# Loads and layer norms placed earlier, and buffers moved, in an attention and mixture-of-experts block

### Which function is being tuned?

```python
xn = layernorm(x)                                   # x: 8 x 4096 x 1024, float32
# attention, one head as wide as the model
q, k, v = xn @ wq.T, xn @ wk.T, xn @ wv.T
q, k = rotary(q), rotary(k)
att = softmax(q @ k.T / 32) @ v @ wo.T
# two shared experts (together 1024 hidden units)
sh = down_s(silu(xn @ wg_s) * (xn @ wu_s))
# 16 routed experts (256 hidden units), top 2 by softmax(xn @ router_w)
ro = sum over the 2 chosen e of comb[e] * down_e(silu(xn @ wg_e) * (xn @ wu_e))
out = x + att + sh + ro
```

### Which lines change?

The three `x` buffers, the two `xr` buffers, the rotary tables, the rotary products `rt`, the query ring `q`, the gathered tokens `xg`, `y` and the down weights `wdx` get other offsets. The fourth x tile of the prologue uses the space of `xr0`, so all four load at once, and the first `xr` load waits for the fourth norm. The three constants are issued by ScalarE instead of SyncE, and ScalarE does one square root of a constant before anything else. Layer norm of the next token tile stands ahead of stages 0 and 3 instead of 2 and 4, its transposes behind stages 1, 2, 4 and 5 instead of 3 to 6. SyncE's order in the first stage is another: the next x loads stand at the end of a token tile. The first two rotary tables are issued inside the first stage, the first three query loads ahead of the last query store, and the first loads of the routed stage in another order.

```diff
+            + [("x%d" % i, M + (0, 4096, 16384)[i], 1024, F32) for i in range(3)]
+            + [("xr%d" % i, M + 8192 + i * 4096, 1024, F32) for i in range(2)]
...
+            [("tab%d" % i, M + i * 4096, 1024, F32) for i in range(2)]
+            + [("rt%d" % i, M + 8192 + i * 2048, 512, F32) for i in range(4)]
...
+            + [("q%d" % i, wk + 8192 + i * 2048, 1024, BF16) for i in range(3)]
+            + [("wdx%d" % i, M + i * 4096, 2048, BF16) for i in range(2)]
+            + [("xg0", wk + 14336, 1024, BF16), ("xg1", M + 8192, 1024, BF16),
+               ("xg2", M + 10240, 1024, BF16)]
+            + [("y%d" % i, M + 12288 + i * 2048, 1024, BF16) for i in range(2)]
...
+    def x_at(self, n):
+        if n == 3:
+            return self.t["xr0"], "xl3", 16
+        k = n if n < 3 else n - 4
+        return self.t["x%d" % (k % 3)], "xl%d" % (k % 3), 16 * (
+            1 if n < 3 else k // 3 + 2)
# s_tensor, s_vector
-                if tt + 1 < NTT and 3 <= j <= 6:
-                    trans(4 * tt + j + 1)
+                if tt + 1 < NTT and j in (1, 2, 4, 5):
+                    trans(4 * tt + 4 + (1, 2, 4, 5).index(j))
-                if tt + 1 < NTT and j in (2, 4):
-                    ln(2 * tt + j // 2 + 1)
+                if tt + 1 < NTT and j in (0, 3):
+                    ln(2 * tt + 2 + j // 3)
# s_scalar (root and norm move as ln does)
+        ac.dma_start(self.csf[:, :], self.csf_d).then_inc(s["cst"], 16)
+        ac.dma_start(self.csb[:, :], self.csb_d).then_inc(s["cst"], 16)
+        ac.dma_start(self.csi[:, :], self.csi_d).then_inc(s["cst"], 16)
         ac.wait_ge(s["cst"], 16 * 3)
+        ac.activation(self.mv[1][:, 4:5], self.csf[:, 98:99], AF.Sqrt)
# s_sync
-            if n >= 3:
-                sy.wait_ge(s["nrm"], n - 2)
+            if n >= 4:
+                sy.wait_ge(s["nrm"], n - 3 if n < 7 else n - 2)
...
+            elif n == 0:                      # xr_load
+                sy.wait_ge(s["nrm"], 4)
...
+        for n in range(4):
+            x_load(n)
         for n in range(4):
             xn_store(n)
+        for k in range(3):
+            x_load(4 + k)
         for tt in range(NTT + 1):
...
             if old:
                 xr_load(pv)
                 xr_load(pv + 1)
+            if more:
+                x_load(nx + 3)
+                xn_store(nx)
+                xn_store(nx + 1)
+            if tt == NTT:
+                self.table(sy, 0)
+                self.table(sy, 1)
+            if old:
                 res_store(pv)
                 xr_load(pv + 2)
             if more:
+                xn_store(nx + 2)
+                xn_store(nx + 3)
             if old:
                 res_store(pv + 1)
                 xr_load(pv + 3)
+            if tt + 2 < NTT:
+                for k in range(3):
+                    x_load(nx + 4 + k)
             if old:
                 res_store(pv + 2)
                 res_store(pv + 3)
# s_gpsimd: piece(1) waits for the load of x1 (was x2), piece(2) for that of the fourth x tile
# a_sync
-        sy.wait_ge(s["nrm"], 4 * NTT)
-        table(0)
-        sy.wait_ge(s["rst0"], 16 * 2 * NTT)
-        table(1)
...
+            else:
+                sy.wait_ge(s["kq"], 8 * NTT - 1)
+                sy.wait_ge(s["qst0"], 16)
+                sy.wait_ge(s["qst1"], 16)
+                for a in range(3):
+                    self.q_load(sy, a)
             q_store(tt, 1)
# b_sync
-        sy.wait_ge(s["rpm"], 4 * 8 * self.NTT)
-        for a in range(3):
-            q_load(a)
# b_gpsimd
+        gp.wait_ge(s["kq"], 63)
+        x_gather(0)
         gp.wait_ge(s["kq"], 64)
         gu_load(0)
-        wd_load(0)
         gu_load(1)
         gp.wait_ge(s["rope"], 16 * self.NTT)
-        x_gather(0)
         x_gather(1)
+        wd_load(0)
```

More of the change, by code:

```diff
@@ L31 @@
     "wv", "wo", "wk", "wq", "rwl",
-    "xl0", "xl1", "xl2", "lnv", "sqd", "nrm", "xtr", "xev", "xst0", "xst1",
+    "xl0", "xl1", "xl2", "xl3", "lnv", "sqd", "nrm", "xtr", "xev", "xst0", "xst1",
     "gmm", "umm", "silu", "hs", "dmm", "xr0", "xr1", "res", "rst0", "rst1",
@@ L130, in __init__ @@
             + [("hsT%d" % i, slot(6 + i), 4096, BF16) for i in range(2)]
-            + [("x%d" % i, M + i * 4096, 1024, F32) for i in range(3)]
-            + [("xr%d" % i, M + 12288 + i * 4096, 1024, F32) for i in range(2)]
+            + [("x%d" % i, M + (0, 4096, 16384)[i], 1024, F32) for i in range(3)]
+            + [("xr%d" % i, M + 8192 + i * 4096, 1024, F32) for i in range(2)]
             + [("xn%d" % i, M + 20480 + i * 2048, 1024, BF16) for i in range(2)]
@@ L139, in __init__ @@
             + [("V%d" % i, self.v_home[i], 4096, BF16) for i in range(8)]
-            + [("rt%d" % i, M + i * 2048, 512, F32) for i in range(4)]
-            + [("tab%d" % i, M + 8192 + i * 4096, 1024, F32) for i in range(2)]
+            + [("tab%d" % i, M + i * 4096, 1024, F32) for i in range(2)]
+            + [("rt%d" % i, M + 8192 + i * 2048, 512, F32) for i in range(4)]
             + [("Qb", M + 16384, 4096, BF16)]))
@@ L299, in ln @@
             for n in (2 * u, 2 * u + 1):
-                x, bst = t["x%d" % (n % 3)], self.bst[n % 2]
-                ve.wait_ge(s["xl%d" % (n % 3)], 16 * (n // 3 + 1))
+                x, sem, k = self.x_at(n)
+                bst = self.bst[n % 2]
+                ve.wait_ge(s[sem], k)
                 for h in range(2):
@@ L354, in s_vector @@
                     resid(4 * (tt - 1) + j // 2)
-                if tt + 1 < NTT and 3 <= j <= 6:
-                    evict(4 * tt + j + 1)
+                if tt + 1 < NTT and j in (1, 2, 4, 5):
+                    evict(4 * tt + 4 + (1, 2, 4, 5).index(j))
         for s4 in range(4):
@@ L378, in norm @@
                 ac.wait_ge(s["xst%d" % (n % 2)], 16 * (n // 2))
-            ac.activation(t["xn%d" % (n % 2)][:, :], t["x%d" % (n % 3)][:, :],
+            ac.activation(t["xn%d" % (n % 2)][:, :], self.x_at(n)[0][:, :],
                           AF.Identity, scale=mv[:, 4 + p:5 + p],
@@ L402, in s_scalar @@
             for j in range(NCH):
-                if tt + 1 < NTT and j in (2, 4):
-                    u = 2 * tt + j // 2 + 1
+                if tt + 1 < NTT and j in (0, 3):
+                    u = 2 * tt + 2 + j // 3
                     root(u)
@@ L416, in x_load @@
         def x_load(n):
-            if n >= 3:
-                sy.wait_ge(s["nrm"], n - 2)
-            sy.dma_start(t["x%d" % (n % 3)][:, :],
-                         self.x_d[n * 128:n * 128 + 128, :]
-                         ).then_inc(s["xl%d" % (n % 3)], 16)
+            buf, sem, _ = self.x_at(n)
+            if n >= 4:
+                sy.wait_ge(s["nrm"], n - 3 if n < 7 else n - 2)
+            sy.dma_start(buf[:, :], self.x_d[n * 128:n * 128 + 128, :]
+                         ).then_inc(s[sem], 16)
         def xn_store(n):
@@ L453, in s_sync @@
             more, old = tt + 1 < NTT, tt > 0
-            if more:
-                for k in range(3):
-                    x_load(nx + k)
             if old:
@@ L462, in s_sync @@
             if more:
-                xn_store(nx)
-                x_load(nx + 3)
+                xn_store(nx + 2)
+                xn_store(nx + 3)
             if old:
@@ L467, in s_sync @@
                 xr_load(pv + 3)
-            if more:
-                xn_store(nx + 1)
-                xn_store(nx + 2)
+            if tt + 2 < NTT:
+                for k in range(3):
+                    x_load(nx + 4 + k)
             if old:
                 res_store(pv + 2)
-            if more:
-                xn_store(nx + 3)
-            if old:
                 res_store(pv + 3)
@@ L492, in s_gpsimd @@
         gp.dma_start(self.rws[:, :], self.rw_d).then_inc(s["rwl"], 16)
-        gp.wait_ge(s["xl2"], 16)
+        gp.wait_ge(s["xl1"], 16)
         piece(1)
-        gp.wait_ge(s["xl0"], 32)
+        gp.wait_ge(s["xl3"], 16)
         piece(2)
@@ L590, in rope @@
                     ve.wait_ge(s["rope"], 2 * pi - 1 + i // 2)
+                elif i % 2 == 0:
+                    ve.wait_ge(s["rst%d" % (i // 2)], 16 * 2 * NTT)
                 ve.tensor_mul(t["rt%d" % i][:, :], a, b).then_inc(s["rpm"], 1)
@@ L604, in rope @@
                 if tt == 0 and c == 0:
-                    ve.wait_ge(s["rst1"], 16 * 2 * NTT)
                     ve.wait_ge(s["xst0"], 16 * 2 * NTT)
@@ L784, in a_scalar, with table @@
                     ac.activation(m3, m3, AF.Exp).then_inc(s["rex"], 1)
+    def table(self, sy, u):
+        s, t = self.s, self.t
+        if u < 2:
+            sy.wait_ge(s["nrm"], 4 * self.NTT)
+        else:
+            sy.wait_ge(s["rpm"], 8 * (u - 1))
+        sy.dma_start(t["tab%d" % (u % 2)][:, :], self.ctab_d[u]
+                     ).then_inc(s["tb%d" % (u % 2)], 16)
     def a_sync(self, sy):
         s, t, NTT = self.s, self.t, self.NTT
[L789 to L793, removed]
         def q_store(tt, half):
@@ L801, in q_store, with q_load @@
```

(25 more changed lines are left out.)

### Where does the old version spend its time?

The page is one execution under the profiler, slowest core; times in us unless marked ns, Lnnn a source line. Parts: engine busy times, 40 slices in busy tenths (PEclk is TensorE's granted clock), DMA queues, the critical chain, the costliest instruction groups (busy, mean ns, idle before and its releaser), DMA issues.

```text
span 2044.9 us, 31540 instructions; the slowest of 8 cores (2024.5 to 2044.9 us)
## 1 busy us (share of the span) xinstructions
PE 1935.4 (95%) x10574; PEld 933.5 (46%) x10574; DVE 1050.7 (51%) x1815; ACT 617.3 (30%) x942; POOL 380.1 (19%) x400
## 2 busy tenths in 40 slices
PE   4888899898999999699999999999999999999998
PEld 1343444343444444255555554555555554444444
DVE  2333333325986777144454444544445446766765
ACT  2312333210111001244444444344444433233322
POOL 1000000000033420122222222222222211111210
PEclk9999999998999999899999999999999999999999
DMA  7766423654222232555656576776666223455442
GB/s 169 163 162 181 145 96 131 176 133 144 73 83 63 73 85 72 133 140 140 140 135 162 137 165 138 156 172 146 146 140 154 84 78 118 146 181 190 152 153 98
DMA packets 103805, 273.53 MB, mean 134 GB/s; under 512 B 26112, under 2 KB 34432, under 8 KB 99552
## 3 DMA queue, kind: packets, MB, share of 16 engines
q0 software_dynamic: 40480, 102.72, 25.7%
q1 hardware_dynamic: 63168, 168.79, 24.5%
HBM read 402.18 MB, written 82.12 MB: 237 GB/s over the span
## 4 chain that ended last, share of the span: by engine, by line
PE 83%; DMA 8%; DVE 3%; ACT 3%; issue 2%; SPq 1%; DVEq 0%; ACTq 0%; POOLq 0%
PE pp L859 22%; PE pb L889 21%; PE pp L538 10%; PE pb L909 7%; PE pp L218 5%; PE pb L553 4%; PE pb L234 3%; PE pb L928 3%; PE pb L874 3%; DMA xr<-x 2%; DMA x<-x 2%; PE pb L900 2%; DMA xn_tok<-xn 1%; PE pb L263 1%; DMA q_sp<-Qb 1%
## 5 line engine op out<-in xcount | busy, mean ns | idle before, releaser
L859 PE MATMUL pp<-K,q 128*128 128x512 bf16 x2048 | 477.8, 380 | 14.5 <-DMA q<-q_sp 14.5
L889 PE MATMUL pb<-V,PT 128*128 128x512 bf16 x2048 | 483.5, 379 | 0.6 <-ACT PT L1127 0.6
L859 PEld LDWEIGHTS pp<-K,q 128*128 128x128 bf16 x2048 | 197.3, 98 | 239.6 <-issue 17.7
L889 PEld LDWEIGHTS pb<-V,PT 128*128 128x128 bf16 x2048 | 191.7, 98 | 194.3 <-issue 1.3
L218 PE MATMUL pp<-xnT,wgu_s 128*128 128x512 bf16 x1024 | 246.3, 397 | 10.2 <-ACT sg L387 9.3
L975 DVE TENSOR_REDUCE sm<-pp 128x1 f32<-128x1024 f32 x128 | 156.6, 1224 | 157.0 <-PE pp L859 146.1
L1108 ACT ACTIVATE P<-pp,sm 128x1024 bf16<-128x1024 f32 x128 | 142.5, 1113 | 274.2 <-DVE sm L983 196.8
L591 DVE TENSOR_TENSOR rt<-pp,tab 128x512 f32<-128x512 f32 x256 | 158.3, 677 | 72.6 <-PE pp L538 67.4
L1005 DVE SCALAR_TENSOR_TENSOR O<-O,sm,pb 128x512 f32<-128x512 f32 x192 | 142.8, 744 | 96.2 <-PE pb L889 92.0
L1231 POOL DMA_INDIRECT wgu<-wgu,widx x79 | 79.1, 1001 | 452.8 <-PE pb L909 378.4
L218 PEld LDWEIGHTS pp<-xnT,wgu_s 128*128 128x128 bf16 x1024 | 101.5, 101 | 133.3 <-issue 31.4
(11 more groups left out here) (125 smaller groups left out, 1829.3 us busy)
## 6 DMA issues: line engine op xcount, KB each, us to landing
y_slot<-y SPq DMA_DIRECT2D x79, 256.0 KB
x<-x SPq DMA_DIRECT2D x32, 512.0 KB, 6.7
xr<-x SPq DMA_DIRECT2D x32, 512.0 KB, 5.6
res_tok<-xr SPq DMA_DIRECT2D x32, 512.0 KB, 2.9
tab<-ctab SPq DMA_DIRECT2D x32, 512.0 KB
rs<-res_tok SPq DMA_DIRECT2D x32, 512.0 KB
att_tok<-rs SPq DMA_DIRECT2D x21, 512.0 KB
dd<-att_tok SPq DMA_DIRECT2D x21, 512.0 KB, 5.8
```

The lines of the kernel that those rows point to most:

```text
L859: mm = pe.matmul(self.pair[i % 2][:, h * 512:h * 512 + 512], Q[:, c * 128:c * 128 + 128], K[:, c * 512:c * 512 + 512], start=(c == 0), sto ...
L889: mm = pe.matmul((self.b4, self.b5)[h][:, :], PT[:, k * 128:k * 128 + 128], V[:, col:col + 512], start=(k == 0), stop=(k == 7))
```

### How long did it take before?

| what | value |
|---|---|
| median of 3 runs | 2046.48 us (2045.54 to 2048.12) |
| profiled execution, its own time | 2046.42 us |
| its span on the slowest core (core 0) | 2044.9 us |
| spans of the 8 cores | 2024.5 to 2044.9 us |
| TensorE matmul busy | 1935.4 us, 95% of the span |
| VectorE busy | 1050.7 us, 51% |
| ScalarE busy | 617.3 us, 30% |
| chain that ended last | PE 83%, DMA 8%, DVE 3%, ACT 3%, issue 2% |

### What did the forecast say?

TensorE was taken to bound nearly everything, so only its gaps ahead of attention could be gained: 4 + 17 + 4 + 9 = 34 us, taken as 30, giving 2016 us, 8 times in 10 between 1999 and 2034.

### Faster or slower?

New time over old: 0.9768, so faster.

The changed kernel takes 1998.83 us (median of 4 runs, 1997.01 to 2002.12) against 2046.48 us of the kernel before: a ratio of 0.9768, with a 95% interval of 0.9749 to 0.9787. That is 48 us less, where 30 were forecast; the time lies at the lower edge of the forecast's range of 1999 to 2034 us. Of every kernel here, executions in which the cores of one half of the chip, or of both, showed a lower granted clock and took longer are left out of the times (one of 2098.31 us of the kernel before, for example).

What follows compares the result with a forecast made beforehand.

Steps and rivals of the forecast that it cites:

- prologue: Ahead of the first gate product: fourth x tile loads without waiting, square root's table loads during x; 4 us gained.
- shared-expert stage: Stage with layer norms and residual traffic: 14 of 28 us TensorE idle time and 3 us of clock cost gained.
- start of attention: Wait of 14.5 us for the query load, now ahead of the last query store: 9 us gained.
- projections: Wait of 5.9 us for rotary products behind a late table; tables no longer share residual buffers: 4 us gained.
- Direction and bound: Whole kernel: faster by over 0.2% at 0.89; TensorE bounds nearly everything, so only its gaps ahead of attention are gained.
- half of the idle time would stay: Shared-expert stage: other half of 28 us idle stays, as x, residual and store traffic wait in one in-order queue.
- The reason given: Shared-expert stage: norms two stages earlier and spread transposes give a late norm two matmul groups of slack; 14 us idle gained.
- strongest way to be slower: Shared-expert stage: VectorE meets the norm before x lands, holding the gate product 5 us in seven tiles; 2055 us.
- reserve for late down weights of the first routed tile: Start of attention: down weights are asked for later and may give part back; 9 us gained of a 14.5 us wait.

### Why was the prediction right, and where it was short?

The main cause: the next token tile's layer norm, and with it TensorE, no longer waits for transfers in the shared-expert stage. From the first to the last gate product a core takes 388.3 us instead of 420.2 (medians of 8 cores). That is 32 of the 48 us gained; with the old order of SyncE's queue and the old places of the norms put back together, it is 418.4 us again and the whole kernel takes 0.9928 of the time before instead of 0.9768. The second cause is the start of attention, 13 us.

The forecast was 30 us less, in a range from 1999 to 2034 us, and the 48 us measured end at its lower edge. The sum came that near in part by luck: 8 us were forecast for the prologue and the projections, which gave 1 us net with the stretch between, so they were 7 us too large; that made up for part of what the other two terms, the stage and the start of attention, were too small by.

**Direction and bound held.** The forecast took only gaps of TensorE ahead of attention as gain, and those are what went. From the first scores to the end only 2.0 us changed, of 1205.5.

**The shared-expert stage was mis-sized: 17 us forecast, 32 measured.** The forecast was 14 us of TensorE's idle time, half of it, and 3 us of what the lower clock cost. The step that failed was that half of the idle time would stay, because x, residual and store traffic still wait for each other in one in-order queue. It is one queue still, but its new order removes the waits that mattered. In the four stretches looked at, 70 to 230 and 350 to 405 us of the span, the idle time of TensorE fell from 28.0 to 6.9 us and the granted clock rose from 0.94, 0.91, 0.94, 0.97 to 0.97, 1.00, 1.00, 1.00 (core 0 before, core 1 after). The clock's cost, busy time times what the clock lacks of 1, fell from about 11 to 1.3 us (43.1 x 0.03), an estimate. That is 21 + 10 = 31 us, where I had 14 + 3. Each part was too small by 7 us, and the clock's by the larger share: the pauses ended nearly all, and nearly all of their cost in clock with them. Over the stage a gate or up matmul takes 385 ns in the mean instead of 397.

**The reason given was only part of the cause.** The forecast put the gain down to norms that begin two stages earlier (the first pair of a tile does, the second begins one stage earlier) and to spread transposes. Taken step by step, the stage fell from 418.4 to 406.0 us by the stores' order (12.4 in the profiled executions, the fourth x load's place among it; the ratios of the whole kernel, 0.9928 and 0.9834, make it 19), to 401.6 by the earlier x loads (4.4, not sure), and to 388.3 by the earlier norms and transposes (13.3), which were not tried one without the other. The stores: ScalarE's norm waits for the store of the tile two before, which shares its buffer, and that store no longer stands behind a load that waits for a residual's store to land. The norms: VectorE now meets the layer norm ahead of the tile's first residual add, so a late residual load doesn't reach it.

**The strongest way to be slower was a true one, and in the first token tile it came.** It said that VectorE meets the norm at the first stage before x has landed, 5 us in each of seven tiles, for 2055 us. With the x loads put back at the head of the token tile just that came: 6 waits, 31.7 us, from 70 to 425 us, and the kernel at 2040.1 us. In the change as made, x is issued at the end of the tile before, and from the second tile on no such wait is in the trace. For the first tile there is no tile before: its next x loads stand in SyncE's order behind the prologue's four stores, and are issued 33 us into the span. (By the kernel's waits the first two could go from the first two norms on, at 20 us.) VectorE waits 13.4 us for them in all (core 1), TensorE 8.7 us behind it, its clock from 35 to 70 us is 0.80 instead of 0.90 (core 1 in both), and the tile takes 49.8 us instead of 44.8. So the stage's 32 us are 37 gained in the other tiles less 5 lost in this one (means of 8 cores); with the norms at their old stages the tile took 44.9 us. Neither earlier loads nor late norms for this one tile were tried.

**The prologue gained nothing; 4 us were forecast**, for a fourth x tile that loads without waiting and for a table load hidden behind x. The first gate product starts at 32.5 us instead of 32.4. The fourth x tile came early, but what TensorE waited for moved. The chain of waits after, core 1, in its first 32 us:

```profile
1.98 13.79 DMA csiS<-csi
...
19.21 1.23 ACT xn L394
20.51 10.82 DMA xn_tok<-xn
31.41 1.25 ACT xn L394
```

ScalarE now begins with the constants, whose last load lands at 15.8 us, over 4 us after VectorE had its statistics of the first pair (11.5 us). Then the fourth norm waits for the store of the second normalized tile, 10.82 us beside x and weight loads, since the two share a buffer. The table load of the square root, 1.28 us, was to be hidden; it now starts when the constants have landed, and ends at 17.1 us, where it ended at 16.9 us before (core 0). (The Trainium skill, "ScalarE: Activation LUTs", section "What ACT_TABLE_LOAD costs", gives 1283 ns for it; this trace agrees.) The constants moved from SyncE's issue to ScalarE's, and the last of them took 13.8 us there. (The Trainium skill, "DMA: Bandwidth & Descriptors", section "Issuing engines are not separate DMA queues", says that loads from either engine run on the same 16 DMA engines and interleave; the 13.79 us of the last of three loads, 0.21 MB together, beside 2 MB of x agree with it.)

**The projections gained nothing net; 4 us were forecast**, for rotary tables that come earlier. They are 6.6 us shorter, and the stretch ahead of them is 5.6 us longer. With the two tables put back behind the residual stores the kernel took 1998.06 us, the same: early tables share the queues with the last residual loads, and the last down products come later by nearly what the tables save.

**The start of attention was nearly right: 9 us forecast, 12.8 measured, and 2.0 more behind it.** With the query loads alone put back behind the last query store, the stretch is 29.0 us instead of 14.0, and the kernel takes 2015.6 us. The 14.0 that are left are the last value products, 13.81 us of work. The reserve for late down weights of the first routed tile wasn't needed: TensorE has no wait for them behind the first scores. The 2 us behind it are the clock: after a wait of 14.5 us the first 16 score matmuls took 5.60 us in the kernel before, and they take 3.45 us now.

The sum of the terms was 34, and 30 was taken; the stretches from the start to the first gate product, over the shared-expert stage, on to the projections, over them, on to the scores and from there to the end give 0.1 - 31.9 + 5.6 - 6.6 - 12.8 - 2.0 = -47.6 us.

### What carries over to other kernels?

Where several engines share one in-order issuing queue, follow a wait through that queue: here a norm waited for the store of an unrelated residual, and moving the stores of the normalized tiles ahead in the order, with one x load, was worth 12.4 us in the profiled executions. Moving a consumer ahead pays only if its load moves too: early norms gave 13.3 us with early x loads and cost 22.8 us (428.8 against 406.0) with late ones, and in the first tile, whose loads stayed behind the prologue's stores, they cost 5 us. So look at the first round of a loop by itself: the wait tables here that begin at 70 us hide this. An earlier load is no gain in itself; the two rotary tables moved a wait of nearly the same size (5.2 of 6.8 us) to the work beside them.

### What did the runs show of the hardware?

- A pause of TensorE costs clock behind it: after waits of 14.5 and 16.7 us the next 16 matmuls took 5.60 and 5.86 us, without a wait 3.45 us. In three stretches of 55 us with 7.5, 6.4 and 7.1 us of idle time the granted clock was 0.91, 0.94 and 0.97; with the idle time gone it was 1.00 in all three.
- The time of a transfer depends on what runs beside it. A residual load of 512 KB took 12.79 us right behind three x loads and 6.20 us away from them, with two table loads issued 3 us behind it; the median of all of them in the kernel before was 5.6 us. The last of three small loads of constants took 13.79 us beside the prologue's traffic, and the last query store took 21.26 us beside the first gathers of weights.
